# A mixed attention and routed-FFN layer on 8 cores: leading TensorE fillers regrouped, and two clears moved from VectorE to GpSimd

## The diff under test

The fillers at the start become 20 in place of 14, all ahead of the wait for the early load. The 4 fillers behind that wait, ahead of the first transposes, are gone, and 1 filler now stands ahead of the wait of stream 0's first projection (`zg`). The clears of the two `shift_cols` tiles move from VectorE, where they stood ahead of the first statistics, to GpSimd, behind its other clears.

```diff
 WARM_COLUMNS = 256
 WARM = {
-    "start": (14, 0), "ln1_T": (4, 0), "ln3_T": (1, 0), "bq": (1, 0), "ln4_T": (0, 8), "f2_routed": (0, 1),
+    "start": (20, 0), "zg": (1, 0), "ln3_T": (1, 0), "bq": (1, 0), "ln4_T": (0, 8), "f2_routed": (0, 1),
 }
@@ -399,6 +399,8 @@
                 pool.memset(v_ones[c][:, :, 0:HD], 0.0).then_inc(set_up.sem, 1)
                 pool.memset(v_ones[c][:, :, HD:HD + 1], 1.0).then_inc(set_up.sem, 1)
                 pool.memset(v_ones[c][:, :, HD + 1:V_STEP], 0.0).then_inc(set_up.sem, 1)
+            for cols in shift_cols:
+                pool.memset(cols[:, :, :], 0.0).then_inc(cols_cleared.sem, 1)
             pool.wait_ge(set_up.sem, 1 + 3 * STREAMS)
             steps = {}
 
@@ -988,8 +990,6 @@
 
             dve.memset(q_stack[BY_TRANSFER].bitcast(F32), 0.0).then_inc(filled.sem, 1)
             dve.memset(k_stack[BY_TRANSFER].bitcast(F32), 0.0).then_inc(filled.sem, 1)
-            for cols in shift_cols:
-                dve.memset(cols[:, :, :], 0.0).then_inc(cols_cleared.sem, 1)
             steps = {}
```

## The program it belongs to

```python
x = x + _L0_attn_a_ref(_layernorm(x), ...)   # q, k, g, v projections, then the recurrence below
x = x + _L0_ffn_ref(_layernorm(x), ...)      # x @ W.T + b, plus the top 2 of 8 experts, rank 16
x = x + _L0_attn_b_ref(_layernorm(x), ...)   # 16 heads of 8, RoPE, softmax over 256 keys
x = x + _L0_ffn_ref(_layernorm(x), ...)

# inside _L0_attn_a_ref
q = h @ Wq + bq; k = sigmoid(h @ Wk + bk); g = sigmoid(h @ Wg + bg); v = h @ Wv + bv
def step(state, xs):
    qi, ki, vi, gi = xs
    state = state * gi[:, :, None] + ki[:, :, None] * vi[:, None, :]
    return (state, jnp.einsum('bk,bkv->bv', qi, state))
```

## Baseline

| what | value |
|---|---|
| three timed runs | 89.12, 89.73, 89.92 us; median 89.73 us |
| profiled execution | 88.49 us, span of its slowest core (core 1) 86.7 us |
| spans, core 0 to 7 | 84.9, 86.7, 86.4, 86.3, 85.0, 86.6, 85.2, 86.2 us |
| mean granted clock, core 0 to 7 | 0.989 to 1.000; 1.00 on every core in all stretches up to 12 us |
| busy, core 1 | PE 82%, DVE 77%, ACT 54%, POOL 30% |
| SyncE's issues of stack placements on the chain, core 1, 45 to 49 us | 0.55, 1.29, 0.55, 0.55 us, then 3.82 us of transfer |
| PE busy from 44 to 54 us | core 1 8.63 us; the other seven 9.99 us |
| PE's second fillers (behind the early load) begin, core 0, 1, 3, 5, 7 | 4.95, 5.31, 4.98, 5.60, 5.22 us |
| first transposes begin, core 0, 1, 3, 5, 7 | 5.81, 5.81, 5.81, 6.43, 6.05 us |

### Its profile

The page is one execution under the profiler, slowest core; times in us unless marked ns, Lnnn a source line. Parts: engine busy times, 40 slices in busy tenths (PEclk is TensorE's granted clock), DMA queues, the critical chain, the costliest instruction groups (busy, mean ns, idle before and its releaser), DMA issues.

```text
span 86.7 us, 1870 instructions; the slowest of 8 cores (84.9 to 86.7 us)
## 1 busy us (share of the span) xinstructions
PE 71.5 (82%) x636; PEld 47.7 (55%) x636; DVE 67.1 (77%) x218; ACT 46.7 (54%) x113; POOL 26.2 (30%) x70
## 2 busy tenths in 40 slices
PE   5948899979956793999999967999999999587550
PEld 3526798958735582845666524654474563255430
DVE  4954899999989896679999755979899444677840
ACT  5034986636231537770487964956687798003310
POOL 7237725730233356302543220020202530005000
PEclk9999999999999999999999999999999999999998
DMA  0953999910000000000004630000000000000011
GB/s 21 145 197 78 218 243 296 397 68 0 0 0 0 11 0 0 0 0 0 4 1 121 168 83 0 0 0 0 8 0 0 0 0 8 0 0 0 0 60 60
DMA packets 3321, 4.74 MB, mean 55 GB/s; under 512 B 240, under 2 KB 2800, under 8 KB 3056
## 3 DMA queue, kind: packets, MB, share of 16 engines
q1 hardware_dynamic: 3312, 4.63, 19.8%
HBM read 3.58 MB, written 0.26 MB: 44 GB/s over the span
## 4 chain that ended last, share of the span: by engine, by line
PE 46%; DVE 21%; issue 8%; ACT 7%; POOL 6%; DMA 4%; SPq 4%; DVEq 0%; POOLq 0%
PE p_o L969 7%; PE p_max L906 5%; DMA stack<-parts 4%; SPq L360 3%; POOL ln_rstd L411 3%; PE p_score L947 2%; PE p_score L941 2%; PE gen L880 2%; PE p_o L880 2%; PE p_score L683 2%; DVE neg_max L1234 2%; ACT parts L493 2%; DVE ln_stats L1015 2%; DVE f_gh L1194 2%; PE gen L770 2%
## 5 line engine op out<-in xcount | busy, mean ns | idle before, releaser
L1234 DVE TENSOR_REDUCE neg_max<-p_max 128x2 f32<-128x512 f32 x32 | 20.3, 684 | 3.9 <-PE p_max L906 3.8
L596 ACT ACTIVATE prob<-p_score 128x512 f32<-128x512 f32 x22 | 12.6, 602 | 5.4 <-PE p_score L947 2.9
L906 PE MATMUL p_max<-stack 64*128 64x256 bf16 x64 | 11.3, 273 | 1.5 <-DMA stack<-parts 1.4
L411 POOL TENSOR_TENSOR ln_rstd<-ln_v,minus_half 128x2 f32<-128x2 f32 x8 | 5.7, 712 | 16.8 <-DVE ln_v L1025 10.5
L969 PE MATMUL p_o<-prob,v_ones 128*32 128x256 f32 x128 | 8.6, 385 | 0.0
L906 PEld LDWEIGHTS p_max<-stack 64*128 64x128 bf16 x64 | 3.8, 94 | 7.1 <-DVE neg_max L1234 3.1
L458 POOL CAST neg_hi<-neg_max 128x8 bf16<-128x8 f32 (+2 forms) x8 | 1.6, 196 | 18.7 <-DVE neg_max L1234 18.7
L941 PE MATMUL p_score<-stack 64*128 64x256 bf16 x44 | 7.2, 272 | 0.0
L947 PE MATMUL p_score<-shift_rows,own 64*128 64x512 bf16 x22 | 7.1, 377 | 0.0
L527 ACT ACTIVATE gated<-gated 128x256 f32<-128x256 f32 x14 | 5.9, 421 | 1.5 <-DVE gated L1075 0.7
L596 ACT ACTIVATE prob<-gen 128x512 f32<-128x512 f32 x10 | 6.0, 600 | 0.1
(11 more groups left out here) (234 smaller groups left out, 180.8 us busy)
## 6 DMA issues: line engine op xcount, KB each, us to landing
select<-in_select SPq DMA_DIRECT2D x1, 1536.0 KB, 12.0
late<-in_late SPq DMA_DIRECT2D x1, 1062.5 KB, 7.6
stack<-parts SPq DMA_DIRECT2D x6, 128.0 KB, 3.0
early<-in_early SPq DMA_DIRECT2D x1, 257.5 KB, 4.0
x_in<-in_x SPq DMA_DIRECT2D x2, 128.0 KB, 3.4
values<-in_values SPq DMA_DIRECT2D x1, 256.0 KB, 4.5
out<-x SPq DMA_DIRECT2D x2, 128.0 KB, 1.9
masks<-in_masks SPq DMA_DIRECT2D x1, 128.0 KB, 3.0
```

Of the source, the lines that this page charges most:

```text
L411: pool.tensor_tensor(m["rstd"][:, :], m["v"][:, :], minus_half[:, :], ALU.pow).then_inc(s["rstd_done"].sem, 1)
L596: act.activation(prob[:, n % BATCH, :, :], p_score[head % 3][:, 0, :].rearrange("p (a t) -> p a t", a=2), ACT.Exp, scale=float(HD) ** -0.5 ...
L906: mm = pe.matmul(p_max[use % 2][:, 0, a * T:(a + 1) * T], q_stack[c][rows, p, a * P:(a + 1) * P], k_stack[c][rows, p, :], start=True, stop ...
L1234: dve.tensor_reduce(neg_max[:, at.c, :, half, n // 2], p_max[use % 2][:, 0, :].rearrange("p (a s) -> p a s", a=TILES), X, ALU.max, negate= ...
```

## Forecast, written ahead of the run

At the start, stream 0's norm chain and the early load with PE's fillers meet at the first transposes. Sum: 89.7 minus about 0.9 is 88.8 us, with 8 chances in 10 between 87.9 and 89.7 us.

## Measured

The kernel now needs 1.8% more time.

The changed kernel takes 90.76 us (median of 5 runs, 90.67 to 91.3) against 89.73 us before. The ratio is 1.018, with a 95% interval of 1.012 to 1.025. The profiled execution took 91.3 us, and its core 3 has a span of 89.5 us.

The account below looks back on a forecast made before the run.

Parts of the forecast that it names:

- The norm chain gains up to 0.45 us without the clears ahead of it: Start, stream 0's norm on VectorE and GpSimd: without the 0.55 us clears it comes up to 0.45 us earlier.
- 20 fillers in a row bring more cores to full TensorE speed by the projections: Start, PE: 20 fillers last until about 5.4 to 5.6 us, closing most of a 1.38 us idle gap; more cores reach full speed.
- GpSimd has time for the clears: Start: GpSimd can take over the two clears, 0.55 us on VectorE; no cost was given for this.
- A late placement can strike any core and eats the rest: PE work from 44 to 54 us: a late placement transfer, as on core 1, can consume the remaining gain.
- A late placement costs about 1.3 us: PE work from 44 to 54 us: core 1 showed 1.36 us less; the price was put at about 1.3 us.
- Past the start, nothing changes on VectorE: After the start: the prediction names no change on VectorE there and gives no size.
- The strongest way to the other side: an idle TensorE ahead of late transposes: First transposes: without fillers behind the load, fast cores start at half speed; with a late placement, 90.3 us; no separate chance.

## Review

### Why the prediction was wrong

The forecast was 88.8 us (87.9 to 89.7 us); the kernel took 90.76 us, 1.8% slower than before.

**The main cause.** Moving the two clears away from VectorE made VectorE's program two instructions shorter. With the shorter program, the last of six DMA transfers at 44 to 50 us (the placements of stream 1's stack, for all of which TensorE waits) landed late far more often: on 5 of 8 cores in the profile after, where it was 1 of 8 before. Over the ten profiles of this case it is 17 of 32 cores with the shorter program (four profiles) and 7 of 48 with the old length (six). On the core that ended last, an 8 KB fetch of instructions among the transfers took 1.7 us, where it took 0.4 us on the same core before, and one issue beside it took 1.9 us in place of 0.55 us. The last transfer then landed 4.5 us after its issue in place of 2.3 us, beside a second fetch of 16 KB. TensorE stood idle for 2.6 us, and its granted clock then read 0.50 from 55 to 58 us. The numbers that show the cause: the kernel before with only VectorE's program made two instructions shorter is slower by 1.0% (ratio 1.010, interval 1.006 to 1.014). The changed kernel with that length restored by two clears of 0.07 us together is faster than the kernel before (0.985, 0.979 to 0.991; by means over nearly all executions, 89.08 against 89.92 us, 0.9%). And the changed kernel whose TensorE does not wait for the placements is not slower either (0.992, 0.986 to 0.999), though a fetch is long in it on 5 of 8 cores.

**A second, smaller cause.** With the shorter program VectorE loses 0.35 us at 16 us on every core: it stands idle for 0.16 us, a GpSimd operation begins ahead of one of VectorE's instead of behind it, and that one takes 0.80 us in place of 0.41 us. This is so on all 32 cores of the four profiles with the shorter program and on none of the 48 cores of the six with the old length. Among the cores that project k and q at full speed, the first placement is issued at 44.57 us on average with the shorter program (21 cores) and at 44.10 us with the old length (28 cores).

**Point by point.**

- *The norm chain gains up to 0.45 us without the clears ahead of it.* It held: the first scaled tile begins at 4.87 to 5.39 us over the eight cores in place of 5.41 us. Only part of it arrives: on a core that was at full TensorE speed before, the k and q projections begin 0.11 us earlier.
- *20 fillers in a row bring more cores to full TensorE speed by the projections.* It held. In the profiles seven of eight cores run them in 1.03 us after, where four of eight did before. Alone, the fillers are worth 0.75% (88.74 us, ratio 0.9925), and only 1 of 80 core spans is over 87.2 us, against 107 of 432 before. The Trainium skill, "TensorE: Matmul & The Clock Gate", section "Part 1: The HAM clock gate", says that the clock is set by how busy TensorE has been lately. The traces agree: the 20 fillers took 4.45 us on six cores, 4.27 and 3.65 us on two whose rate rose while they ran, and seven cores came out of them or shortly behind them at full rate. The eighth, with the same fillers, still ran its projections in 1.91 us.
- *GpSimd has time for the clears.* It held and did not matter. They ran from 2.69 to 3.25 us, ahead of the work that GpSimd had next, at 4.12 us; and two tiny instructions more on GpSimd alone changed nothing (0.9999).
- *A late placement can strike any core and eats the rest.* This is the step that failed. I had the wait, its price of 1.3 us and the core that showed it, and took its frequency for the same before and after. It was the thing that the change altered: 18 of 40 core spans are over 87.2 us after, 107 of 432 before, and in the profiles PE waits on 5 of 8 cores after and on 1 of 8 before. The slowest of eight cores sets the time, so a wait on one core in eight and a wait on five in eight are not the same kernel.
- *A late placement costs about 1.3 us.* It was also sized too small. The wait was 1.3 to 2.6 us on the five cores. On the core that ended last, at 89.5 us, TensorE stood idle for 2.6 us, and then needed 35.0 us to its end, where all other cores needed 34.0 to 34.1 us from the same matmul on: so the half clock cost 1.0 us. Against the core that ended at 85.1 us without a wait the difference is 4.4 us, of which 0.7 us is a later first placement (44.82 against 44.14 us).
- *Past the start, nothing changes on VectorE.* The forecast took this as given and had no term for it. VectorE lost 0.35 us at 16 us on every core, more than the 0.11 us of the norm chain's gain that arrived.
- *The strongest way to the other side: an idle TensorE ahead of late transposes.* It did not come about. Only one core began the projections at half speed, where four had.

**What stays open.** That the 8 KB fetch is VectorE's own is inferred: its start, counted from the first placement issue, is 1.88 to 1.99 us on 30 of the 32 cores of the four profiles with the shorter program, and 1.71 to 1.81 or 2.07 to 2.14 us on 44 of the 48 cores of the six with the old length, while a longer GpSimd program left it where it was on seven of eight cores. Over all ten profiles it took over 1 us on 13 of the 34 cores where it started at 1.87 to 1.99 us and on 4 of the other 46; why, no run tells. Whether the long fetch holds up the transfers or both are held up by a third thing isn't shown either. The way from the program's length to the time is shown; that it goes by the fetches is read from the profiles. All 17 cores with an 8 KB fetch over 1 us had a late last placement, but so had 7 cores on which that fetch took 0.31 to 0.72 us, four of them with the shorter program and PE waiting (core 1 of the changed kernel: fetch 0.47 us, last placement 4.3 us). The 16 KB fetch ran beside it on all of them, as it does in all of these kernels, and no run took that fetch away. Nor does any run tell why VectorE stands idle for 0.16 us at 16 us with the shorter program.

### What to carry to other kernels

A change that adds or drops instructions on an engine can cost time far from where they stood: here two fewer on VectorE cost 0.35 us at 16 us and more waits at 52 us. Where PE waits for transfers issued back to back, look in the DMA view for instruction packets among them, and at how long the last transfer took, on all cores, before and after. Compare equal stretches of each engine as well, for a small loss that every core has doesn't show as a wait. If a change that should help doesn't, restore the program's length with two tiny instructions and time it: here that separated a gain of 0.9 to 1.5% from a loss of 1.8%. In a kernel of eight cores, read a rare wait by how many cores it strikes, and give its price with the half clock that can follow it (1.0 us, on one of five waiting cores).

### What the runs showed of the hardware

- Beside an 8 KB instruction packet of 1.1 to 2.5 us, one issue of SyncE takes 1.0 to 2.1 us in place of 0.55 us (17 cores of ten profiles). On three of these cores whose DMA view was read, the stream of queued SBUF transfers falls from some 200 GB/s to about 30 GB/s or less for some 1 us beside it.
- A VectorE operation on 128x256 that takes 0.41 us takes 0.79 to 0.82 us when a GpSimd operation of the same shape has begun 0.2 us ahead of it (32 cores); when VectorE begins first, it takes 0.41 us and GpSimd's 0.97 us in place of 0.73 us.
- After PE's last work ahead of the wait (ended at 51.9 us) and a restart at 54.48 us, PE's first matmuls, up to 54.8 us, were still at full rate (0.27 to 0.29 us for 256 columns); then, from 54.9 us, the granted clock read 0.50 for over 3 us and the same matmuls took 0.42 us. The fall came behind the restart, not in the idle time. Four other cores of the same profile stood idle for 1.3 to 2.3 us there and kept the full clock. In a profile of the changed kernel with two tiny clears added on VectorE, one core fell to half after only 1.6 us of idle, so the length of the idle time alone doesn't decide it.
- The granted clock read 1.00 on all cores in the first 9 us of the kernel before, while the four k and q matmuls took 1.03 us on some cores and 1.63 to 1.91 us on others. In the start only the durations tell the speed.
